# A two-part graph network on one core: layer-norm sums moved to ScalarE, the first map begun ahead of the tables, single offset loads, other product parts

## The chip, the cores and the metric

One Trainium2 chip, one of its NeuronCores. The metric is device time in microseconds (us) of one execution, lower is better. PE is TensorE (PEld its weight loads), DVE is VectorE, ACT is ScalarE, POOL is GpSimd, SP is SyncE; SP, ACT and POOL also issue DMAs.

## The reference

The input is a graph of N = 3125 nodes with 256 features and E = 53125 edges sorted by destination, 17 for each node on average. Everything is fp32.

```python
h = max(layernorm(x), 0)
# first network
h = h @ W_in + b_in
for l in range(3):
    pooled = segment_sum(edge_weight * h[dst], src) + h
    hid = relu(batchnorm(pooled @ W1[l] + b1[l]))
    h = relu(batchnorm(hid @ W2[l] + b2[l]))
x = x + h
# second network
h = max(layernorm(x), 0)
e = relu(edge_attr @ ee_w1 + ee_b1) @ ee_w2 + ee_b2     # self edges have edge_attr 0
agg = segment_sum(h[src] + e, dst)
out = x + layernorm(three dense layers of (1 + eps) * h + agg)
```

## The kernel before

The nodes stand in NB = 25 blocks of 128 rows. The sums over edges become dense products: a matrix A of edge weights (and later a matrix C of edge counts) lies in device memory, 3200 rows of 3128 columns; it is cleared by ACT's DMAs (`clear_rows`, L1020, and `clear_counts`, L1031), filled by POOL's scatters (`write_once`, L463; 416 for A, one after the other, then 416 for C), and read back by SP in 25 row blocks into five slots called `ring`, as the moving operand of PE's matmuls (L1473).

The program is one straight list for each engine, held together by semaphores. In order:

1. **Search** (L577 to L607). An index must be scattered once, with the sum of the weights of equal edges. DVE compares each edge's key with the next 39 (`compare`, `ewD`, steps i = 0 to 38), and PE sums the hits in banks 0 and 1 (`add_equal`, L1264). Between the steps DVE does three other jobs, by a dictionary named `between` (L573). DVE then finishes the tables `tbl` and `totD`, PE turns them (`turn_tables`, L1287, L1297, semaphore `turnA`), DVE copies them out (`take_table`, L609) and makes `keyC` (L616). With `tabA` POOL begins to scatter.
2. **First norm and first map.** DVE takes mean and variance of x's rows (`bn_stats` L621, `bn_aggr` L624), ACT the root (L1041), DVE reciprocal and shift (L626, L627). Then, block by block, ACT writes the normalized block (`first_norm`, L1045), PE turns it (`turn_input`, L1299), ACT copies it out as `hT` (L1056), PE multiplies by W_in (`map_input`, L1307), DVE adds b_in (L632, semaphore `win_done`). PE may be two blocks ahead of DVE.
3. **Edges** (PE L1326, ACT L1067, DVE L634). Each engine first reads a flag and branches. ACT then writes the self edges' part relu(ee_b1) into `S_T` (`own_edges`, L1059), which DVE's first step waits for (L635). The edge attributes come in NGR = 104 groups of 512 edges, by SP, four groups ahead (L367). For each group PE turns the attributes, ACT copies them (L1071), PE applies ee_w1 (L1346, L1350), ACT writes the high part (L1078), DVE the low part (`low_parts`, L646) and the one-hot rows of the destinations (`one_hots`, L639), and PE sums the edges of each destination (L1364). Two groups make a pair u: DVE adds the pair's banks (`pair_sum`, L656), PE turns the sum (L1374), and DVE adds it to `S_T` at a column that depends on the data (`add`, L665). That column must be in a register: `offsets(i)` (L668) loads four from the table `blkoff`. On DVE the groups run in a loop of eight groups an iteration (`body`, L674; 13 of them, the first and the last written out), and each iteration begins with the four offsets of the iteration before, of which it needs one, and its own four. ACT issues the clearing of A (a block every third group) and of C (from group 60, a block every second group) in between.
4. **First product** (L1449). It goes in parts of blocks, `PARTS` (L295): in each part PE takes the part's blocks against A's first 1536 columns (g = 0), then again against the rest (g = 1). ACT or DVE then adds the part to `PT`. `turn_tables` for C stands ahead of the second part. SP loads block k for g = 0 only when all scatters up to `last_scatter(k)` (L68), which is 17(k+1)+15 and at most 415, have landed (L409), and SP takes its loads in PE's order. A part exists so that early blocks can be used while later ones are still being scattered.
5. Two more products and dense layers with batch norms, then C's product and the three dense layers of the second network. Nothing of this is changed.

Of the kernel before, what the change touches and what calls it, by code (L numbers as in the profile page):

```python
# [8 lines left out]
ALU = mybir.AluOpType  # L9
ACT = mybir.ActivationFunctionType  # L10
AX = mybir.AxisListType
ds = bass.ds

P = 128
N = 3125
D = 256
# [79 lines left out]
def build(nc, t, out):  # L96
    with ExitStack() as ctx:
# [36 lines left out]
        part = put("part", [RP, 2, SC], st_at)  # L134
# [12 lines left out]
        eqC = put("eqC", [NR, 2, RE], pt_at + 23104)  # L147
        w2 = put("w2", [P, KH, HID], pt_at)
# [100 lines left out]
        mv = own("mv", [P, NB, 2])  # L249
        sd = own("sd", [P, NB])  # L250
# [44 lines left out]
        PARTS = ((0, 13), (13, 20), (20, NB))  # L295
# [199 lines left out]
        def _(dve):  # L495
# [77 lines left out]
            between = {6: check_order, 10: windows, 13: take_flag}  # L573
# [45 lines left out]
            dve.wait_ge(S["x_in"], 32)  # L619
            for b in range(NB):  # L620
                dve.bn_stats(st[:, b, :], x_nm[:, b, :]).then_inc(S["ln_var"], 1)  # L621
            dve.wait_ge(S["ln_var"], NB)
            for b in range(NB):
                dve.bn_aggr(mv[:, b, :], st[:, b, :]).then_inc(S["ln_var"], 1)  # L624
            dve.wait_ge(S["ln_sd"], 1)
            c(dve.reciprocal(rs[:, :], sd[:, :]))  # L626
            dve.scalar_tensor_tensor(nb[:, :], mv[:, :, 0], -1.0, rs[:, :], ALU.mult, ALU.mult).then_inc(S["ln_nb"], 1)  # L627

            dve.wait_ge(S["win_in"], 32)
            for b in range(NB):  # L630
                dve.wait_ge(S["w_mm"], b + 1)
                dve.tensor_tensor(h_nm[:, b, :], bank[2 + b % 2][:, 0:D], b_in[:, :], ALU.add).then_inc(S["win_done"], 1)  # L632

            def edges(ps_):  # L634
                dve.wait_ge(S["s_init"], 1 + 2 * DH)  # L635
# [32 lines left out]
                def offsets(i):  # L668
                    if isinstance(ps_, int):
                        return nc.values_load_multi_w_load_instructions(  # L670
                            blkoff[0:1, ds(i * 4, 4)], engines=[mybir.EngineType.DVE], min_val=0, max_val=WIN)[1]
                    return [ps_ * P] * 4

                def body(i, head, tail):  # L674

                    before = None if head else offsets(i - 1)[3]
                    offs = offsets(i)
                    for q in range(8):
                        low_parts(i * 8 + q, q % 2)
# [4 lines left out]
                        u = i * 4 + q // 2 - 1  # L684
                        if q % 2 == 0:
                            pair_sum(u, (q // 2 + 1) % 2)
                        else:
                            add(u, (q // 2 + 1) % 2, offs[q // 2 - 1] if q > 1 else before)
                    return offs
# [5 lines left out]
                offs = body(NGR // 8 - 1, False, True)  # L695
                pair_sum(NG2 - 1, (NG2 - 1) % 2)
                add(NG2 - 1, (NG2 - 1) % 2, offs[3])
# [316 lines left out]
        def _(act):  # L1014
# [23 lines left out]
            for b in range(FG):  # L1038
                clear_rows(b)
            act.wait_ge(S["ln_var"], 2 * NB)  # L1040
            act.activation(sd[:, :], mv[:, :, 1], ACT.Sqrt, bias=epsc[:, 0:1]).then_inc(S["ln_sd"], 1)  # L1041
# [9 lines left out]
            for b in range(NB):  # L1051
                if b + 2 < NB:
                    first_norm(b + 2)
                act.wait_ge(S["w_mm"], max(b - 2, 0))
                act.wait_ge(S["tr_mm"], b + 1)
                act.copy(hT[:, b % 3, :, :], bank[b % 2][:, 0:D].rearrange("p (m n) -> p m n", m=DH)  # L1056
                         ).then_inc(S["h0T"], 1)

            def own_edges():  # L1059

                act.wait_ge(S["vec_in"], 16 * (len(COLS) + len(mvec) + 3))
                for m in range(DH):
                    for c0, w in ((0, LDA), (LDA, NP - LDA)):
                        act.activation(S_T[:, m, c0:c0 + w], zt[:, 0:w], ACT.Relu,
                                       bias=vec["L1_gnn_ee_b1"][:, m:m + 1]).then_inc(S["s_init"], 1)
# [32 lines left out]
            with act.If(flag):  # L1098
# [5 lines left out]
                own_edges()  # L1104
                with act.Fori(0, NB) as pas:
                    edges(pas)
            with act.Else():
                act.wait_ge(S["tabA"], 2)
                own_edges()
# [520 lines left out]
```

## Time and profile before

| | |
|---|---|
| time, median of 3 runs | 2168.49 us (2166.54 to 2172.27) |
| the profiled execution, its own time | 2165.95 us |
| its span, first to last instruction | 2164.2 us |
| mean granted TensorE clock | 0.975 |
| busy: PE, PEld, DVE, ACT, POOL | 93%, 54%, 38%, 26%, 38% |

The span is one execution; what lies around it is 1.75 us. A row of a timeline begins with the start and the duration in us, and has in brackets how long the engine sat idle before it and what ended that. An engine's name with a q is its sequencer. An "x8" behind a row is the number of instructions that it stands for.

### The profile page before, as it was taken

To read this page: it belongs to the slowest core of one execution; us is meant where nothing else is said; L and a number is where in the kernel's file an instruction comes from. 1 tells how busy PE (TensorE), PEld (TensorE's weight loads), DVE (VectorE), ACT (ScalarE), POOL (GpSimd) and SP (SyncE) were. 2 spreads that over 40 slices of the span, in tenths; PEclk is the share of its full clock that TensorE was granted. 3 is DMA by queue.
4 is the path that set the end of the run, shared out by engine and by line. 5 is a ranking of instruction groups with operands and counts; after the bars stand their busy time and mean duration, and the time that the engine had idled before them with its cause. 6 is when DMAs were issued, how large, how long until landed. Compare 5 with 4: busy or idle time off the path is not lost.

```text
span 2164.2 us, 20266 instructions
## 1 busy us (share of the span) xinstructions
PE 2023.1 (93%) x7007; PEld 1169.1 (54%) x7007; DVE 822.0 (38%) x1570; ACT 564.8 (26%) x1039; POOL 818.5 (38%) x844
## 2 busy tenths in 40 slices
PE   6688999989999999999999999989989899999994
PEld 2366666644544544455544455458964354556673
DVE  8857777785011320000220000265430424535554
ACT  0164454410000240000330000442022533535451
POOL 0277777777777777777773000000000000000000
PEclk8899999999999999999999999989999999999998
DMA  8036668884454224444225444058820000000000
GB/s 268 11 115 214 211 232 301 311 327 155 150 149 149 89 61 149 152 153 156 74 74 146 149 152 150 0 198 277 316 76 0 0 0 8 5 8 10 8 9 14
DMA packets 108728, 271.90 MB, mean 126 GB/s; under 512 B 45775, under 2 KB 72990, under 8 KB 103251
## 3 DMA queue, kind: packets, MB, share of 16 engines
q1 hardware_dynamic: 67778, 189.79, 27.2%
q10 hardware_dynamic: 14224, 80.33, 9.8%
q0 software_dynamic: 26624, 0.48, 0.9%
q8 instruction: 58, 0.95, 0.2%
q14 instruction: 44, 0.35, 0.1%
HBM read 186.81 MB, written 83.70 MB: 125 GB/s over the span
## 4 chain that ended last, share of the span: by engine, by line
PE 90%; DVE 4%; issue 2%; ACT 2%; DMA 2%; SPq 0%; ACTq 0%; DVEq 0%
PE bank L1473 37%; PE bank L1561 16%; PE bank L1512 6%; PE bank L1441 6%; PE bank L1364 5%; PE bank L1350 4%; PE bank L1549 4%; PE bank L1582 4%; PE bank L1346 2%; PE bank L1271 2%; PE bank L1336 1%; PE bank L1312 1%; PE bank L1421 1%; DMA chunk<-in_edge_attr 1%; DMA ring<-C_d 1%
## 5 line engine op out<-in xcount | busy, mean ns | idle before, releaser
L1473 PE MATMUL bank<-ring,h_nm 128*128 128x512 f32 (+2 forms) x2100 | 798.7, 539 | 3.5 <-PE bank L1473 1.5
L1473 PEld LDWEIGHTS bank<-ring,h_nm 128*128 128x128 f32 x2100 | 394.7, 190 | 372.5 <-issue 199.4
L460 POOL DMA_INDIRECT A_d<-wS,idxA x416 | 417.7, 1004 | 214.6 <-issue 124.7
L460 POOL DMA_INDIRECT C_d<-cnt,idxC x416 | 398.3, 958 | 126.9 <-issue 126.5
L1561 PE MATMUL bank<-za,w 128*128 128x512 f32 (+2 forms) x896 | 341.2, 543 | 12.2 <-ACT za L1217 12.2
L1561 PEld LDWEIGHTS bank<-za,w 128*128 128x128 f32 x896 | 171.3, 192 | 180.1 <-issue 133.1
L646 DVE SCALAR_TENSOR_TENSOR emb<-bank,emb 128x512 fp32r<-128x512 f32 x208 | 133.9, 685 | 79.6 <-ACT emb L1078 58.4
L778 DVE BATCH_NORM_STATS2 bst<-HT 128x6 f32<-128x512 f32 (+2 forms) x42 | 26.3, 626 | 329.0 <-ACT HT L1118 329.0
L1155 ACT COPY PT<-bank 128x512 f32<-128x512 f32 (+2 forms) x28 | 14.9, 531 | 509.6 <-PE bank L1473 509.6
L1364 PE MATMUL bank<-emb,hot 128*128 128x512 f32 x416 | 124.9, 422 | 23.9 <-issue 23.1
L1078 ACT ACTIVATE emb<-bank 128x512 fp32r<-128x512 f32 x208 | 113.1, 596 | 108.2 <-PE bank L1350 108.2
L1512 PE MATMUL bank<-ring,h1hi 128*128 128x398 f32 (+1 forms) x350 | 131.4, 376 | 3.3 <-DMA ring<-C_d 2.9
L948 DVE TENSOR_TENSOR acc<-acc,sq 128x512 f32<-128x512 f32 (+2 forms) x84 | 52.4, 624 | 206.3 <-ACT sq L1201 206.1
L1512 PE MATMUL bank<-ring,h1lo 128*128 128x398 f32 (+1 forms) x350 | 128.6, 367 | 0.0
L1350 PE MATMUL bank<-ee,aT 64*128 64x256 f32 x832 | 110.5, 385 | 0.0
L827 DVE COPY h_nm<-bank 128x256 f32<-128x256 f32 (+1 forms) x50 | 21.1, 424 | 229.6 <-PE bank L1421 229.4
L1364 PEld LDWEIGHTS bank<-emb,hot 128*128 128x128 f32 x416 | 70.6, 189 | 69.0 <-issue 43.2
L1582 PE MATMUL bank<-w,zb 128*128 128x256 f32 (+1 forms) x400 | 91.2, 387 | 10.7 <-DVE y L966 6.9
L1582 PEld LDWEIGHTS bank<-w,zb 128*128 128x128 f32 (+1 forms) x400 | 75.1, 190 | 28.1 <-issue 8.5
L1350 PEld LDWEIGHTS bank<-ee,aT 64*128 64x128 f32 x832 | 81.9, 192 | 10.0
L1549 PE MATMUL bank<-S_T,w 128*128 128x512 f32 (+2 forms) x224 | 85.1, 538 | 1.6 <-DVE S_T L919 1.6
L1196 ACT ACTIVATE zb<-bank,mb 128x512 f32<-128x512 f32 (+2 forms) x56 | 35.2, 629 | 182.7 <-PE bank L1561 182.6
(188 smaller groups left out, 1892.0 us busy)
## 6 DMA issues: line engine op xcount, KB each, us to landing
ring<-A_d SPq DMA_DIRECT2D x75, 795.0 KB, 4.3
ring<-A_d SPq DMA_DIRECT2D x75, 768.0 KB, 4.3
C_d<-zt ACTq DMA_DIRECT2D x25, 1564.0 KB
ring<-C_d SPq DMA_DIRECT2D x25, 795.0 KB, 4.3
ring<-C_d SPq DMA_DIRECT2D x25, 768.0 KB, 4.1
chunk<-in_edge_attr SPq DMA_DIRECT2D x103, 128.0 KB
A_d<-wS,idxA POOLq DMA_INDIRECT x416
C_d<-cnt,idxC POOLq DMA_INDIRECT x416, 2.6
```

The source lines that it names most:

```text
L460: pool.indirect_dma_start(dram[:, :], bass.IndirectOffsetOnAxis(ap=idx[:, j:j + 1], axis=0), values[:, j:j + 1], None).then_inc(S[f"{name} ...
L646: dve.scalar_tensor_tensor(emb[:, slot, 2 * r:2 * r + 2, 1, :], bank[2 + 2 * slot + r][:, :].rearrange("p (j f) -> p j f", j=2), 0.0, emb[ ...
L948: dve.tensor_tensor(acc[s][:, 0:w], acc[s][:, 0:w], sq[:, oc % 2, 0:w], ALU.add).then_inc(S["m_acc"], 1)
L1078: act.activation(emb[:, g % 2, 2 * r:2 * r + 2, 0, :], bank[2 + 2 * (g % 2) + r][:, :].rearrange("p (j f) -> p j f", j=2), ACT.Relu).then_ ...
L1350: ins = pe.matmul(pair[h][:, r * D:r * D + D], aT[h * EA:h * EA + EA, g % 2, r, :], ee1[h * EA:h * EA + EA, :], start=False, stop=r == 1)
L1364: ins = pe.matmul(bank[6 + u % 2][:, :], hot[:, g % 2, j, :], emb[:, g % 2, j % 2 * 2 + j // 2, :, :].rearrange("p h f -> p (h f)"), start ...
L1441: ins = pe.matmul(bank[o_ % 8][:, 0:n], w[:, l, kk, m * P:m * P + P], src[:, kk, c0:c0 + n], start=kk == 0, stop=kk == DH - 1)
L1473: ins = pe.matmul(bank[q][:, 0:w], h_nm[:, k, m * P:m * P + P], ring[:, n_ % NSLOT, at:at + w], start=opens, stop=closes)
L1512: ins = pe.matmul(bank[q][:, 0:w], part_[:, k, m * P:m * P + P], ring[:, n_ % NSLOT, at:at + w].bitcast(F32R), start=k == 0 and h == 0, st ...
L1549: ins = pe.matmul(bank[n_ % CB][:, 0:w], w1[:, kk, oc * P:oc * P + P], S_T[:, kk, c0:c0 + w], start=kk == 0, stop=kk == DH - 1)
L1561: ins = pe.matmul(bank[n_ % CB][:, 0:w], w2[:, kk, oc * P:oc * P + P], za[:, kk, 0:w], start=kk == 0, stop=kk == KH - 1)
L1582: ins = pe.matmul(bank[6 + b % 2][0:r, 0:D], zb[p % 2][:, kk, at:at + r], w3[:, kk, :], start=kk == 0, stop=kk == KH - 1)
```

## The change

x's row sums move to ACT, in two passes over x (sum, then squares of the differences), which stand behind the clearing of A's first five blocks. DVE's step for reciprocal and shift moves into the search, ahead of the last product of its step 38. `own_edges` for S_T's second half goes behind the sums, for its first half in four pieces of 800 columns into ACT's loop of the first map. PE turns blocks 0 and 1 and maps block 0 ahead of `turn_tables`. Banks are exchanged accordingly (2, 3, 6, 7), and a table that is used only in a branch that these inputs do not take is moved. DVE loads one offset a pair, behind `pair_sum` and ahead of `low_parts` of odd groups. `PARTS` goes from 13, 7, 5 blocks to 13, 9, 3.

```diff
@@ -292,7 +294,7 @@
 
 
 
-        PARTS = ((0, 13), (13, 20), (20, NB))
+        PARTS = ((0, 13), (13, 22), (22, NB))
 
         def stream(product):
             n_ = product * 2 * NB
...
@@ -570,7 +572,13 @@
                 dve.tensor_scalar(general[:, :], bad[0:1, 0:1], float(RE - RESTE), None, ALU.is_gt
                                   ).then_inc(S["flag_done"], 1)
 
-            between = {6: check_order, 10: windows, 13: take_flag}
+            def norm_vectors():
+
+                dve.wait_ge(S["ln_sd"], 1)
+                c(dve.reciprocal(rs[:, :], sd[:, :]))
+                dve.scalar_tensor_tensor(nb[:, :], mu[:, :], -1.0, rs[:, :], ALU.mult, ALU.mult).then_inc(S["ln_nb"], 1)
+
+            between = {6: check_order, 10: windows, 13: take_flag, last: norm_vectors}
...
@@ -616,23 +624,13 @@
             c(dve.scalar_tensor_tensor(keyC[:, :], sH[:, inner], float(LDA), dH[:, inner], ALU.mult, ALU.add))
 
 
-            dve.wait_ge(S["x_in"], 32)
-            for b in range(NB):
-                dve.bn_stats(st[:, b, :], x_nm[:, b, :]).then_inc(S["ln_var"], 1)
-            dve.wait_ge(S["ln_var"], NB)
-            for b in range(NB):
-                dve.bn_aggr(mv[:, b, :], st[:, b, :]).then_inc(S["ln_var"], 1)
-            dve.wait_ge(S["ln_sd"], 1)
-            c(dve.reciprocal(rs[:, :], sd[:, :]))
-            dve.scalar_tensor_tensor(nb[:, :], mv[:, :, 0], -1.0, rs[:, :], ALU.mult, ALU.mult).then_inc(S["ln_nb"], 1)
-
             dve.wait_ge(S["win_in"], 32)
             for b in range(NB):
                 dve.wait_ge(S["w_mm"], b + 1)
-                dve.tensor_tensor(h_nm[:, b, :], bank[2 + b % 2][:, 0:D], b_in[:, :], ALU.add).then_inc(S["win_done"], 1)
+                dve.tensor_tensor(h_nm[:, b, :], bank[6 + b % 2][:, 0:D], b_in[:, :], ALU.add).then_inc(S["win_done"], 1)
 
             def edges(ps_):
-                dve.wait_ge(S["s_init"], 1 + 2 * DH)
+                dve.wait_ge(S["s_init"], 7)
 
                 def one_hots(g, slot):
                     dve.wait_ge(S["e_mm"], ps_ * NGR + g + 1)
...
@@ -665,36 +663,35 @@
                     dve.tensor_tensor(tgt, tgt, bank[1][:, 0:D].rearrange("p (m n) -> p m n", m=DH),
                                       ALU.add).then_inc(S["e_add"], 1)
 
-                def offsets(i):
+                def offset(u):
                     if isinstance(ps_, int):
                         return nc.values_load_multi_w_load_instructions(
-                            blkoff[0:1, ds(i * 4, 4)], engines=[mybir.EngineType.DVE], min_val=0, max_val=WIN)[1]
-                    return [ps_ * P] * 4
+                            blkoff[0:1, ds(u, 1)], engines=[mybir.EngineType.DVE], min_val=0, max_val=WIN)[1][0]
+                    return ps_ * P
 
                 def body(i, head, tail):
 
-                    before = None if head else offsets(i - 1)[3]
-                    offs = offsets(i)
                     for q in range(8):
+                        u = i * 4 + q // 2 - 1
+                        if q % 2 and not (head and q < 2):
+                            off = offset(u)
                         low_parts(i * 8 + q, q % 2)
                         if not tail or q < 7:
                             one_hots(i * 8 + q + 1, (q + 1) % 2)
                         if head and q < 2:
                             continue
-                        u = i * 4 + q // 2 - 1
                         if q % 2 == 0:
                             pair_sum(u, (q // 2 + 1) % 2)
                         else:
-                            add(u, (q // 2 + 1) % 2, offs[q // 2 - 1] if q > 1 else before)
-                    return offs
+                            add(u, (q // 2 + 1) % 2, off)
 
                 one_hots(0, 0)
                 body(0, True, False)
                 with dve.Fori(1, NGR // 8 - 1) as i:
                     body(i, False, False)
-                offs = body(NGR // 8 - 1, False, True)
+                body(NGR // 8 - 1, False, True)
                 pair_sum(NG2 - 1, (NG2 - 1) % 2)
-                add(NG2 - 1, (NG2 - 1) % 2, offs[3])
+                add(NG2 - 1, (NG2 - 1) % 2, offset(NG2 - 1))
 
             dve.wait_ge(S["flag_done"], 1)
             flag = dve.value_load(general[0:1, 0:1], min_val=0, max_val=1)
...
@@ -1037,8 +1034,26 @@
             act.wait_ge(S["x_in"], 32)
             for b in range(FG):
                 clear_rows(b)
+
+            for b in range(NB):
+                act.activation(h_nm[:, b, :], x_nm[:, b, :], ACT.Copy, scale=1.0 / D,
+                               accum_out=mu[:, b:b + 1]).then_inc(S["ln_var"], 1)
+            act.wait_ge(S["ln_var"], NB)
+            for b in range(NB):
+                act.activation(h_nm[:, b, :], x_nm[:, b, :], ACT.Square, scale=-1.0,
+                               bias=mu[:, b:b + 1], accum_out=ssq[:, b:b + 1]).then_inc(S["ln_var"], 1)
             act.wait_ge(S["ln_var"], 2 * NB)
-            act.activation(sd[:, :], mv[:, :, 1], ACT.Sqrt, bias=epsc[:, 0:1]).then_inc(S["ln_sd"], 1)
+            act.activation(sd[:, :], ssq[:, :], ACT.Sqrt, scale=1.0 / D, bias=epsc[:, 0:1]).then_inc(S["ln_sd"], 1)
+
+            def own_edges(m, c0, w):
+
+                act.activation(S_T[:, m, c0:c0 + w], zt[:, 0:w], ACT.Relu, bias=vec["L1_gnn_ee_b1"][:, m:m + 1]
+                               ).then_inc(S["s_init"], 1)
+
+
+            act.wait_ge(S["vec_in"], 16 * (len(COLS) + len(mvec) + 3))
+            own_edges(1, 0, LDA)
+            own_edges(1, LDA, NP - LDA)
             act.wait_ge(S["ln_nb"], 1)
...
@@ -1051,18 +1066,13 @@
             for b in range(NB):
                 if b + 2 < NB:
                     first_norm(b + 2)
+                if b in (4, 8, 12, 16):
+                    act.wait_ge(S["turnA"], 1)
+                    own_edges(0, (b // 4 - 1) * 800, 800)
                 act.wait_ge(S["w_mm"], max(b - 2, 0))
                 act.wait_ge(S["tr_mm"], b + 1)
-                act.copy(hT[:, b % 3, :, :], bank[b % 2][:, 0:D].rearrange("p (m n) -> p m n", m=DH)
+                act.copy(hT[:, b % 3, :, :], bank[2 + b % 2][:, 0:D].rearrange("p (m n) -> p m n", m=DH)
                          ).then_inc(S["h0T"], 1)
-
-            def own_edges():
-
-                act.wait_ge(S["vec_in"], 16 * (len(COLS) + len(mvec) + 3))
-                for m in range(DH):
-                    for c0, w in ((0, LDA), (LDA, NP - LDA)):
-                        act.activation(S_T[:, m, c0:c0 + w], zt[:, 0:w], ACT.Relu,
-                                       bias=vec["L1_gnn_ee_b1"][:, m:m + 1]).then_inc(S["s_init"], 1)
 
             def edges(ps_):
                 def turned(g):
...
@@ -1101,12 +1111,10 @@
                 for b in range(NB):
                     clear_counts(b)
                 act.wait_ge(S["brute_done"], E // KC + 2)
-                own_edges()
                 with act.Fori(0, NB) as pas:
                     edges(pas)
             with act.Else():
                 act.wait_ge(S["tabA"], 2)
-                own_edges()
                 edges(0)
 
             act.wait_ge(S["vec_in"], 16 * (len(COLS) + len(mvec) + 3))
...
@@ -1292,16 +1300,12 @@
                                            ident[0:NR, 0:NR])
                 ins.then_inc(S[name], 1)
 
-            pe.wait_ge(S["flag_done"], 1)
-            pe.wait_ge(S["dup_done"], 1)
-            turn_tables(4, tbl, totD, "turnA")
-
             def turn_input(b):
                 pe.wait_ge(S["h0"], b + 1)
                 if b >= 2:
                     pe.wait_ge(S["h0T"], b - 1)
                 for m in range(DH):
-                    ins = pe.transpose(bank[b % 2][:, m * P:m * P + P], h_nm[:, b, m * P:m * P + P], ident[:, :])
+                    ins = pe.transpose(bank[2 + b % 2][:, m * P:m * P + P], h_nm[:, b, m * P:m * P + P], ident[:, :])
                 ins.then_inc(S["tr_mm"], 1)
 
             def map_input(b):
...
@@ -1309,12 +1313,16 @@
                 if b >= 2:
                     pe.wait_ge(S["win_done"], b - 1)
                 for kk in range(DH):
-                    ins = pe.matmul(bank[2 + b % 2][:, 0:D], hT[:, b % 3, kk, :], W_in[:, kk, :], start=kk == 0,
+                    ins = pe.matmul(bank[6 + b % 2][:, 0:D], hT[:, b % 3, kk, :], W_in[:, kk, :], start=kk == 0,
                                     stop=kk == DH - 1)
                 ins.then_inc(S["w_mm"], 1)
 
             pe.wait_ge(S["win_in"], 32)
+            pe.wait_ge(S["flag_done"], 1)
             for b in range(NB + 1):
+                if b == 2:
+                    pe.wait_ge(S["dup_done"], 1)
+                    turn_tables(4, tbl, totD, "turnA")
                 if b < NB:
                     turn_input(b)
                 if b:
```

## Rows read from the trace of the kernel before

**Rows 1.** The chain that ended last, by engine (page, part 4)

```profile
PE 90%; DVE 4%; issue 2%; ACT 2%; DMA 2%; SPq 0%; ACTq 0%; DVEq 0%
```

**Rows 2.** The chain in order of time (start us, us, what): the first norm

```profile
87.61 8.28 DVE st L621 x25
...
95.90 1.77 DVE mv L624 x25
```

**Rows 3.** The same chain: stalls at DVE's loop, the first and last of 12

```profile
164.11 1.53 issue
...
432.28 4.33 issue
```

**Rows 4.** Windows: us, each engine's busy time, PEclk, DMA share, GB/s

```profile
420.00:432.00 12.00, 12.00 (x75) 8.39 (x76) 9.41 (x16) 6.68 (x15) 9.26 (x10) 1.00 0.93 336
142.26:164.20 21.94, 21.84 (x134) 15.24 (x134) 16.50 (x28) 11.69 (x25) 17.06 (x17) 1.00 0.74 263
```

**Rows 5.** DVE's timeline: reciprocal, shift, first and last (25th) addition of b_in

```profile
98.05 0.32 DVE L626 RECIPROCAL rs<-sd 128x25 f32<-128x25 f32 x1 [0.39 <-ACT sd L1041]
98.40 0.19 DVE L627 SCALAR_TENSOR_TENSOR nb<-mv,rs 128x25 f32<-128x25 f32 x1
102.72 0.42 DVE L632 TENSOR_TENSOR h_nm<-bank,b_in 128x256 f32<-128x256 f32 x1 [4.14 <-PE bank L1312]
...
128.70 0.42 DVE L632 TENSOR_TENSOR h_nm<-bank,b_in 128x256 f32<-128x256 f32 x1 [0.44 <-PE bank L1312]
```

**Rows 6.** Timeline of the edges' start, PE and ACT

```profile
133.51 0.48 PE L1336 MATMUL bank<-ident,chunk 128*128 128x128 f32 x2 [4.85 <-issue]
...
136.52 0.35 ACT L1071 COPY aT<-bank 128x256 f32<-128x256 f32 x1
...
137.01 0.66 PE L1336 MATMUL bank<-ident,chunk 128*128 128x128 f32 x2 [3.02 <-ACT aT L1071]
```

**Rows 7.** ACT's groups, 33 to 140 us: busy us, mean ns, idle before

```profile
L1046 ACT ACTIVATE h_nm<-x_nm,nb,rs 128x256 f32<-128x256 f32 x25 | 14.8, 600 | 0.6 <-DVE nb L627 0.6
...
L1064 ACT ACTIVATE S_T<-zt,v_L_gnn_ee_b 128x3128 f32<-128x3128 f32 x2 | 5.8, 2894 | 3.0 <-issue 3.0
L1041 ACT ACT_TABLE_LOAD x1 | 1.3, 1283 | 33.1 <-issue 33.1
```

**Rows 8.** DVE's timeline: products of the search's steps 37 and 38

```profile
77.28 1.39 DVE L594 TENSOR_TENSOR ewD<-eqD,wH 104x512 f32<-104x512 f32 x2
```

**Rows 9.** The offsets' line: ns min/median/max, first and last start

```profile
L670 DVEq FUSED_REGOPS  x111: 70/183/190, 137.1 to 433.1; - x111
...
L670 DVEq TENSOR_LOAD <-blkoff x25: 343/673/1100, 136.7 to 431.5; - x25
```

**Rows 10.** DVE's sequencer ahead of one pair_sum (columns as rows 9)

```profile
L655 DVEq EVENT_SEMAPHORE  x1: 21/21/21, 175.8 to 175.8; - x1
```

**Rows 11.** DVE's timeline of the same pair

```profile
176.78 0.68 DVE L656 TENSOR_REDUCE gsum<-bank 128x256 f32<-128x512 f32 x1
177.62 1.29 DVE L646 SCALAR_TENSOR_TENSOR emb<-bank,emb 128x512 fp32r<-128x512 f32 x2 [0.16 <-ACT emb L1078]
```

**Rows 12.** POOL's timeline: the one scatter of A that waited for A's clearing

```profile
180.72 0.95 POOL L460 DMA_INDIRECT A_d<-wS,idxA  x1 [4.60 <-DMA A_d<-zt]
```

**Rows 13.** Window, scatters of A alone: us, POOL busy, PEclk, DMA, GB/s

```profile
602.05:640.00 37.95, 25.85 (x27) 1.00 0.54 150
```

**Rows 14.** The chain in order of time: second part of product 0

```profile
602.13 36.09 PE bank L1473 x84
```

**Rows 15.** DMA issues: KB each, median us from issue to landing

```profile
ring<-A_d SPq DMA_DIRECT2D x75, 795.0 KB, 4.3
...
C_d<-cnt,idxC POOLq DMA_INDIRECT x416, 2.6
```

**Rows 16.** PE's timeline: its wait for the last edge attributes

```profile
450.94 0.54 PE L1336 MATMUL bank<-ident,chunk 128*128 128x128 f32 x2 [3.57 <-DMA chunk<-in_edge_attr]
```

**Rows 17.** The window around that wait (columns as rows 4)

```profile
447.00:462.00 15.00, 9.13 (x42) 5.57 (x40) 7.23 (x13) 2.79 (x6) 11.48 (x12) 0.87 1.03 405
```

More of the change, by code:

```diff
@@ L133, in build @@
         totD = put("totD", [NR, RE], st_at + 10752)
-        part = put("part", [RP, 2, SC], st_at)
         h_at = region(NB * D * 4)
@@ L147, in build @@
         eqC = put("eqC", [NR, 2, RE], pt_at + 23104)
+        part = put("part", [RP, 2, SC], pt_at + 27200)
         w2 = put("w2", [P, KH, HID], pt_at)
@@ L249, in build @@
         mv = own("mv", [P, NB, 2])
+        mu = own("mu", [P, NB])
+        ssq = own("ssq", [P, NB])
         sd = own("sd", [P, NB])
```

## The prediction

> **What bounds the kernel now.** I read the chain of work that ended last first. PE carries 90% of it [rows 1], so a stage is worth only what PE gets back there. In order of time the chain leaves PE in three places that the change touches.
>
> First, between the tables and the first map DVE is on the chain: 25 statistics from 87.61, then 25 aggregates [rows 2], then root, reciprocal and shift, norm, turn, map. DVE adds the first block's b_in only at 102.72 and the last at 128.70 [rows 5]. Second, at the edges' start PE turns the first attributes at 133.51, but the second only at 137.01, when ACT has copied the first; ACT's copy starts at 136.52, behind `own_edges` [rows 6]. Third, in the edges the chain shows a stall at each of the 12 borders of DVE's iterations of eight groups. The first is at 164.11, the last at 432.28 [rows 3].
>
> What is late next is not on that chain. POOL's scatters of A run one by one, and the first product may use a block only when its scatters have landed. At 602.05 there are 27 of 416 left [rows 13], and just then, at 602.13, the second part begins [rows 14].
>
> **The change part by part.** Times are against the profiled execution: 2165.95 us, 2.5 below the median of the three runs shown.
>
> *Sums on ACT.* DVE loses 50 small instructions and reciprocal and shift behind `keyC`. What is added is 50 ACT passes of 128x256 and a root. ACT is idle from 33.1 on, with its one table load behind it at 34.4 [rows 7]. The trace has no pass with a sum. A norm of the same shape takes 0.60 us [rows 7]; below, a sum could cost nothing more, above I allow twice, 1.2. I take 0.60: 34.4 + 50 x 0.60 = 64.4. DVE asks for the root ahead of step 38's product, which starts half way through the pair of products at 77.28, near 77.9 [rows 8]. So each pass may take 0.87 before anybody waits. The self edges' second half, 2.9 us [rows 7], fits in front of the norm as well. On DVE, reciprocal and shift now stand in the search: 98.05 to 98.59 [rows 5], so 0.55 later for the last product, PE's last sum, the tables, POOL's first scatter and everything behind.
>
> *First map ahead of the tables.* DVE is free for block 0 when it used to begin its statistics, 87.61, plus 0.55: 88.2. PE has turned two blocks and mapped one by then, in its wait for DVE's tables. The first addition moves from 102.72 to 88.2, 14.5 us. The pace behind it, 25.98 us for 24 blocks [rows 5], is PE's and ACT's and stays. Into ACT's loop come four pieces of 800 columns: 800/3128 of 2.894 [rows 7] is 0.74 each. Bounds for PE are 0 (ACT's slack takes them) and 4 x 0.74 = 3.0; ACT's norm and copy take 0.60 and some 0.35 [rows 6, 7] of 1.08 us a block, which leaves it little, so I take the middle, 1.5. Gain 13.0. PE's wait for the tables now has turn and map of blocks 1 and 2 queued behind it, but DVE itself comes to block 0 only after copying those tables out; ACT's wait for `turnA`, at block 4, is past by then. Moving banks and the unused table costs nothing.
>
> *`own_edges` away from the edges' start.* PE's second turn then waits only for its first, 0.48, and a copy, 0.35: from 133.51 that is 134.4 instead of 137.01. Gain 2.6, bounded by 0 and the 3.0 for which PE waited [rows 6]. The branch before it, 4.85 of idle [rows 6], stays.
>
> *Single offsets.* The 11 iterations from 164.11 to 432.28 take 268.2 [rows 3]; the eight groups of the first, written-out iteration, where nothing stalls, take 21.9 [rows 4]. So a border costs (268.2 - 11 x 21.94)/11 = 2.44 us, 12 borders 29.3. DVE's sequencer explains it: two loads of 0.67 and eight unpackings of 0.18 [rows 9] are 2.8 us with DVE's datapath empty. After the change there are 52 loads with one unpacking each, 0.86 at the median, 1.28 at the longest. Do they show? They stand behind the wait of `pair_sum`. The sequencer passes that wait at 175.8, while the engine starts `pair_sum` at 176.78 and the next `low_parts` at 177.62 [rows 10, 11]: the sequencer is 1.8 us ahead of the place where the load's time would be missed, more than 1.28. So I cost them at nothing, and the cover is that lead. If it is lost, the price is up to 52 x 1.28 = 66.6. Gain 29.3. The loads of attributes, four groups ahead, stay hidden: at 420 to 432, between two borders, PE already has its full pace with 336 GB/s moved [rows 4].
>
> Here a rule of the Trainium skill speaks against the change (*DMA: Bandwidth & Descriptors*, section *Latency and other measured facts*): a register load has a floor of about 0.6 us, and the compiler groups four to spread it. The trace has loads of 0.343 [rows 9], so the floor does not hold here. If nothing covered the loads, the page's price would give 52 x (0.60 + 0.18) = 40.6 us, and 2162 for the kernel.
>
> *Parts of 13, 9, 3.* The product's work is the same, and so is the number of evictions. But the second part now asks for blocks 20 and 21 in its first pass. Without that, the sum is 13.0 + 2.6 + 29.3 = 44.9, and the second part would start at 602.13 - 44.9 = 557.2. Block 21 is its ninth, due after 8 x 36.09/7 = 41.2 [rows 14], at 598.4. It needs scatters up to 17 x 22 + 15 = 389, whose issue is the first of the last 27, at 602.1 [rows 13]. That issue moves by +0.55 (tables), and by -4.3, because the one scatter that waited 4.60 for A's clearing [rows 12] finds it done when ACT's edges start 15 us earlier; POOL's other steps are not touched. So 598.4. It lands 2.6 later (the nearest row is C's scatters), then SP loads the block, 4.3 [rows 15]: 605.3. SP waits in order, so the loads of the second pass queue behind it, but they are short. PE waits 6.9 us and comes back with a lower clock: around a wait of 3.57 the granted clock was 0.87 over 15 us [rows 16, 17], which is 15 x 0.13 = 2.0 lost. Bounds: no wait at all if scatters gain 7 us more, 10 if the fill's 4.3 do not come back.
>
> **The sum:** 44.9 - 6.9 - 2.0 = 36.0, so 2165.95 - 36.0 = 2130 for a profiled execution, and 2131 with part of the 2.5 to the median. Since the scatters bind, small errors in the first three terms do not show: 9 us of them are given back at block 21.
>
> **The rivals.** (1) *The scatters don't bind* (POOL speeds up when the edges end earlier): all 44.9 stay, 2121. For it: no row says how much of POOL's step is DVE's or the DMAs' doing; against it: the same work is only moved.
>
> (2) *The sums on ACT are late.* At 1.2 us a pass they end at 94.4, 16.5 behind DVE's need; search, tables and scatters all move by that: 2130 + 16.5 = 2146.5. For it: no row has a sum; against it: it needs more than 0.87.
>
> (3) *The loop's branch, not the loads, makes the stalls.* Then only 15.6 come, and block 21 is in time: 2150. Against it: the stall at 164.11 stands at the loop's entry, where nothing jumps back [rows 3].
>
> (4) *The other side: single loads stand in DVE's path.* If each of the 52 blocks `low_parts` for its whole length, PE waits for every odd group. It decides from (29.3 + 15.6)/52 = 0.86 us a pair on, just the median load with its unpacking; at the longest load it is 66.6 - 44.9 = 21.7 slower, 2188. For it: the trace has no load behind `pair_sum`, and at the borders DVE did wait; against it: the lead of 1.8 us.
>
> **How the numbers follow.** Forecast 0.50, rival 1 0.20. A mixture toward rivals 2 and 3, loads that show in part or late sums, 2135 to 2150, 0.21. Rival 4 0.09, of which 0.05 is slower by over 0.3% (6.5 us, about what a measurement of this kernel tells from no change) and 0.04 within. So faster 0.91, same 0.04, slower 0.05. The range holds the forecast, rival 1 with 2 us for its own bounds, and the third case up to rival 2: 2119 to 2147.
>
> **What the profile after would show.** ACT's 50 passes between 34 and 65 us, and step 38's product on DVE without a wait longer than 0.6. The first addition of b_in at 88, the last near 116; PE's second turn 1 us behind its first. No stall of PE at the borders, with 22 us for each eight groups up to group 99, and 52 loads on DVE's sequencer. The product's second part starts near 557, and its block 21 waits some 7 us for SP, which waits for POOL; the third part has no wait. Wrong would be: a wait of DVE for ACT in the search (rival 2), `low_parts` of odd groups later than ACT's high part by more than 0.2 (rival 4), stalls that stay at the borders (rival 3), a second part without a wait (rival 1).

## The result and the profile after

The changed kernel takes 2138.28 us (median of 4 runs, 2135.45 to 2140.4) against 2167.51: ratio 0.9857, interval 0.9829 to 0.9885. Beside three experiments on one chip it was measured again: 0.9858 (0.9831 to 0.9885). It is faster, and 7 us slower than forecast.

The profiled execution takes 2135.45 us with a span of 2133.4, so 30.5 us less than before. Read in the order of the prediction. DVE's timeline in the search first: reciprocal and shift stand ahead of the last product and waited for nothing. Then the first two additions of b_in (one row for both) and the last, which answer to [rows 5].

```profile
77.47 0.30 DVE L578 RECIPROCAL rs<-sd 128x25 f32<-128x25 f32 x1
77.80 0.19 DVE L579 SCALAR_TENSOR_TENSOR nb<-mu,rs 128x25 f32<-128x25 f32 x1
...
86.78 0.76 DVE L630 TENSOR_TENSOR h_nm<-bank,b_in 128x256 f32<-128x256 f32 x2
...
112.79 0.42 DVE L630 TENSOR_TENSOR h_nm<-bank,b_in 128x256 f32<-128x256 f32 x1 [0.44 <-PE bank L1316]
```

ACT's groups from 33 to 118 us (columns as [rows 7]): a pass with a sum is two records, the pass and the read of the accumulator.

```profile
L1043 ACT ACTIVATE h_nm<-x_nm,mu 128x256 f32<-128x256 f32 x25 | 12.3, 493 | 0.0
L1039 ACT ACTIVATE h_nm<-x_nm 128x256 f32<-128x256 f32 x25 | 10.0, 401 | 0.0
...
L1039 ACT ACTIVATION_READ_ACCUMULATOR h_nm<-x_nm 128x1 f32 x25 | 4.7, 187 | 0.0
```

PE's timeline at the edges' start (as [rows 6]) and at their end (as [rows 16]), where the wait has grown from 3.57 to 5.99; behind it the product's start, which was at 461.91 before.

```profile
117.60 0.66 PE L1344 MATMUL bank<-ident,chunk 128*128 128x128 f32 x2 [4.85 <-issue]
118.86 0.66 PE L1344 MATMUL bank<-ident,chunk 128*128 128x128 f32 x2 [0.60 <-ACT aT L1081]
...
406.58 0.69 PE L1344 MATMUL bank<-ident,chunk 128*128 128x128 f32 x2 [5.99 <-DMA chunk<-in_edge_attr]
...
417.78 2.08 PE L1481 MATMUL bank<-ring,h_nm 128*128 128x512 f32 x2 [0.84 <-DVEq L747]
```

PE's group of the sums over edges, first of the kernel before (130 to 462 us), then of the kernel after (117 to 418 us). Of the 23.1 us that PE lost ahead of them without a releaser, at the loop's borders, nothing is left.

```profile
L1364 PE MATMUL bank<-emb,hot 128*128 128x512 f32 x416 | 124.9, 422 | 23.9 <-issue 23.1 <-DVE emb L646 0.8
```

```profile
L1372 PE MATMUL bank<-emb,hot 128*128 128x512 f32 x416 | 124.9, 422 | 0.8 <-DVE emb L644 0.8
```

The offsets' line, which answers to [rows 9]: 52 single loads, at the median 0.899.

```profile
L668 DVEq TENSOR_LOAD <-blkoff x52: 301/899/1196, 128.3 to 415.8; - x52
```

And the product. The chain of the kernel after, in order of time, leaves PE for a scatter and a load; PE's timeline has the wait, 8.57, and the window its granted clock.

```profile
602.12 2.14 DMA A_d<-wS,idxA
604.52 4.78 DMA ring<-A_d
609.35 8.17 PE bank L1481 x12
617.81 48.37 PE bank L1481 x144
...
699.41 21.23 PE bank L1449 x56
...
757.60 5.15 PE bank L1481 x12
```

```profile
609.35 2.93 PE L1481 MATMUL bank<-ring,h_nm 128*128 128x512 f32 x3 [8.57 <-DMA ring<-A_d]
...
600.00:615.00 15.00, 6.43 (x9) 2.51 (x8) 1.44 (x3) 0.00 (x0) 11.34 (x13) 0.66 0.65 240
```

At the product's start the gain is 461.91 - 417.78 = 44.1 us. Its 12 matmuls at 609.35 take 8.17, where the same 12 take 5.15 later in this chain. At the first linear map, 699.41 instead of 730.41, 31.0 are left. So 13.1 of 44.1 are given back inside the product.

And scatter 389, whose issue the prediction moved from 602.1 to 598.4, is issued at 602.12, though the wait of 4.60 for A's clearing [rows 12] is gone (POOL's waits for A's DMAs are 0.6 in all) and POOL starts 0.82 earlier (86.52 instead of 87.34). Something takes 5 us from POOL. Its timeline in the edges shows what: its steps, 1.26 us where nothing disturbs them, come in fours, with two longer ones. DVE's timeline of the same stretch stands behind it.

```profile
288.69 1.30 POOL L462 DMA_INDIRECT A_d<-wS,idxA  x1 [0.31 <-issue]
290.30 0.96 POOL L462 DMA_INDIRECT A_d<-wS,idxA  x1 [0.30 <-issue]
291.56 1.07 POOL L462 DMA_INDIRECT A_d<-wS,idxA  x1 [0.30 <-issue]
292.93 0.96 POOL L462 DMA_INDIRECT A_d<-wS,idxA  x1 [0.30 <-issue]
294.20 1.29 POOL L462 DMA_INDIRECT A_d<-wS,idxA  x1 [0.30 <-issue]
```

```profile
288.48 0.68 DVE L637 TENSOR_TENSOR hot<-iota,relT 128x512 fp32r<-128x512 f32 x1
289.08 0.68 DVE L654 TENSOR_REDUCE gsum<-bank 128x256 f32<-128x512 f32 x1
289.91 1.29 DVE L644 SCALAR_TENSOR_TENSOR emb<-bank,emb 128x512 fp32r<-128x512 f32 x2
291.12 0.68 DVE L637 TENSOR_TENSOR hot<-iota,relT 128x512 fp32r<-128x512 f32 x1
291.72 0.41 DVE L663 TENSOR_TENSOR S_T<-S_T,bank 128x256 f32 x1
```

The long scatters begin inside a `one_hots`, at 288.69 and 291.56, and end 0.83 us behind its end: 289.16 + 0.83 = 289.99 and 291.80 + 0.83 = 292.63. A scatter that begins inside `low_parts`, `pair_sum` or `add` has its 0.96. `one_hots` is the only one of the four whose two operands both lie in SBUF; the others have one in a PSUM bank. The Trainium skill has this in *SBUF — State Buffer*, section *SBUF: two separate sides*: VectorE and GpSimd share a pair of ports as an exclusive lock, and an instruction of VectorE with two SBUF inputs holds it against a GpSimd instruction that reads SBUF. The trace agrees, with up to 0.34 us a scatter.

Counting each scatter that begins inside a `one_hots` and adding what it takes over 0.956: 82 scatters and 16.2 us before, 96 and 21.3 after. The loop now has no stalls, so a pair takes 5.5 us (294.20 - 288.69). That is just four scatters with two hits, 4 x 1.262 + 0.34 + 0.11 = 5.50, and the two engines stay in step with two hits in each pair; before, every border shifted them. That is the 5.1 us: 602.10 - 0.82 - 4.3 + 5.1 = 602.1.

### The profile page after: what moved, and what is told of

Same layout as the page of the kernel before. It is cut to its first block, busy times and chain, and to the rows that moved or that the text cites. A ratio compares the mean times of both kernels' runs of the same rounds, so it can differ in the third digit from the quotient of the medians.

```text
span 2133.4 us, 20269 instructions
## 1 busy us (share of the span) xinstructions
PE 2023.4 (95%) x7007; PEld 1170.5 (55%) x7007; DVE 813.0 (38%) x1520; ACT 588.4 (28%) x1142; POOL 823.6 (39%) x844
## 4 chain that ended last, share of the span: by engine, by line
PE 68%; POOL 18%; issue 7%; DVE 4%; DMA 1%; ACT 1%; SPq 0%; DVEq 0%; POOLq 0%
PE bank L1481 29%; POOL A_d L462 18%; PE bank L1569 16%; PE bank L1520 6%; PE bank L1449 6%; PE bank L1557 4%; PE bank L1590 4%; PE bank L1279 2%; PE bank L1429 1%; DMA ring<-C_d 1%; DVE rstd L953 1%; PE bank L1580 0%; DMA A_d<-wS,idxA 0%; PE bank L1275 0%; DVE ewD L602 0%
## 5 line engine op out<-in xcount | busy, mean ns | idle before, releaser
L1481 PE MATMUL bank<-ring,h_nm 128*128 128x398 f32 (+2 forms) x2100 | 803.2, 541 | 12.3 <-DMA ring<-A_d 8.6
L462 POOL DMA_INDIRECT A_d<-wS,idxA x416 | 422.9, 1017 | 209.5 <-issue 125.9
```

The source lines that it names most:

```text
L462: pool.indirect_dma_start(dram[:, :], bass.IndirectOffsetOnAxis(ap=idx[:, j:j + 1], axis=0), values[:, j:j + 1], None).then_inc(S[f"{name} ...
L1481: ins = pe.matmul(bank[q][:, 0:w], h_nm[:, k, m * P:m * P + P], ring[:, n_ % NSLOT, at:at + w], start=opens, stop=closes)
```

## The experiments

**Whether block 21 holds the product up.** Parts of 13, 7, 5 and of 13, 8, 4 in the changed kernel.

```diff
-        PARTS = ((0, 13), (13, 22), (22, NB))
+        PARTS = ((0, 13), (13, 20), (20, NB))
```

> The changed kernel with the old parts of 13, 7, 5 blocks. Theory: the scatters of A bind only because the second part asks for block 21 in its first pass. From the product's start to its last block the kernel before takes 730.41 - 461.91 = 268.5 us, the changed one 699.41 - 417.78 = 281.6; with the old parts no block is late (block 19 needs scatter 355, issued near 566, and is due near 589), so 13.1 us come back and the time is about 2125. Rival: the scatters bind at any parts, or a later stage takes the gain back: then it stays at 2138.

```diff
+        PARTS = ((0, 13), (13, 21), (21, NB))
```

> The changed kernel with parts of 13, 8, 4 blocks: one block fewer in the second part. Theory: it is block 21 alone. In the changed kernel the load of block 20 was issued at 583.07 and takes 4.5, so it is there at 587.6; it is due at 558 + 7 x 5.15 = 594. So no wait either, 2125 as with 13, 7, 5. Rival: what costs is the size of the second part, block by block: then half way, near 2132.

Beside them ran the changed kernel itself.

> The changed kernel itself, as the measure for the three that run beside it on the same chip: near 2138 us, ratio to the kernel before 0.986. In its product PE waits 8.6 us at block 21 of the second part.

Measured against the kernel before: 2137.4 us, 0.9858 (0.9831 to 0.9885) for the changed kernel, whose trace has a wait of 10.06 at block 21 this time, 2130.5, 0.9829 (0.9802 to 0.9856) with 13, 7, 5, and 2121.3, 0.9783 (0.9756 to 0.981) with 13, 8, 4. The chain of the latter in the second part, with no DMA in it:

```profile
559.07 41.24 PE bank L1481 x96
600.30 0.29 issue
600.59 43.03 PE bank L1481 x128
```

Both products take 270.0 us, 11.6 less than the changed kernel's 281.6; so the wait at block 21 is what was lost, and one block fewer is enough. But 13, 7, 5 came out 5 us above the 2125 expected and 13, 8, 4 4 below, so the two were repeated together.

> The same kernel as in the experiment with parts 13, 7, 5, once more beside 13, 8, 4. In the first comparison it took 2130.5, against 2121.3 with 13, 8, 4, though both traces show a product of 270.0 us without a late block. Theory: the parts do not matter as long as no block is late, and the 9 us are the granted clock of those executions (0.976 to 0.978 against 0.979 to 0.981): the two are within 4 us this time. Rival: 13, 8, 4 is faster for itself: again 9 us apart.

> The same kernel as in the experiment with parts 13, 8, 4, once more. Theory: within 4 us of 13, 7, 5, near 2125. Rival: again 9 us faster than it.

This time 2128.1, 0.9826 (0.9801 to 0.9851), and 2126.0, 0.9813 (0.9788 to 0.9838): 2 us apart, inside the intervals. So that one of the two is better for itself is not shown, and neither is that the 9 us were the clock.

Behind the product the executions differ by themselves. From the first linear map to the end the two traces of the changed kernel take 2133.4 - 699.41 = 1434.0 and 2139.6 - 700.15 = 1439.4, the two with 13, 7, 5 take 2127.8 - 689.28 = 1438.5 and 2126.1 - 690.30 = 1435.8. So a difference of some 5 us between two traces says nothing about the parts there. One such place, where PE's granted clock is 0.83 in one and 1.00 in the other, 13, 7, 5 first (its times are 10 us earlier):

```profile
1060.00:1070.00 10.00, 7.79 (x18) 3.56 (x19) 2.02 (x6) 9.21 (x14) 7.56 (x9) 0.83 0.02 0
```

```profile
1070.00:1080.00 10.00, 7.74 (x23) 3.74 (x23) 2.59 (x7) 9.21 (x14) 7.56 (x9) 1.00 0.11 14
```

Why it falls there was not found.

**Whether `one_hots` holds the scatters up.** The parts stay 13, 9, 3.

```diff
-                    dve.tensor_tensor(hot[:, slot, :, :], iota[:, :].unsqueeze(1).to_broadcast([P, GT, P]),
-                                      relT[:, :, ds(g, 1)].to_broadcast([P, GT, P]), ALU.is_equal
-                                      ).then_inc(S["e_hot"], 1)
+                    for j in range(GT):
+                        ins = dve.tensor_scalar(hot[:, slot, j, :], iota[:, :], relT[:, j, ds(g, 1)], None, ALU.is_equal)
+                    ins.then_inc(S["e_hot"], 1)
```

> The changed kernel, parts 13, 9, 3, with one_hots written as four compares of 128 columns of iota with one number for each partition, in place of one compare of two tiles of 512 columns. Theory: a scatter that begins while one_hots runs waits for its end (96 of the 416 scatters, 21 us in all), and that is why scatter 389 was issued at 602. With one tile as operand in place of two the scatters go at their free pace of 1.262 us, scatter 389 is issued near 580, block 21 is there by 590, due at 598: no wait, 2125. The four pieces may take 0.40 us longer than the one before DVE's slack of 0.79 us a pair is gone. Rival: the DMAs of the edges slow the scatters, or a compare with one tile blocks them just as long: then 389 stays near 602 and the time at 2138 or, with longer pieces, above.

2123.9 us, 0.9796 (0.9768 to 0.9824). Scatter 389 is issued at 582.85, 19 us earlier; no load is waited for in the second part. In windows of the scatters alone (us, POOL busy, clock, DMA, GB/s), the changed kernel first, a step in the edges is busy 217.51/206 = 1.056 us against 212.93/221 = 0.963:

```profile
120.00:400.00 280.00, 217.51 (x206) 0.99 0.80 280
```

```profile
120.00:400.00 280.00, 212.93 (x221) 0.99 0.80 280
```

```profile
582.85 0.96 POOL L462 DMA_INDIRECT A_d<-wS,idxA  x1 [0.30 <-issue]
```

DMA share and GB/s are the same, so the DMAs were not the cause. But the pieces are not without effect. Some 80 scatters begin inside the four pieces and lose 2.1 us together, none more than 0.11. One of them, with the four pieces (one row) in which it begins:

```profile
294.61 0.86 DVE L638 TENSOR_SCALAR hot<-iota,relT 128x128 fp32r<-128x128 f32 x4
...
295.29 1.01 POOL L462 DMA_INDIRECT A_d<-wS,idxA  x1 [0.30 <-issue]
```

It ends 0.83 behind the last piece's end (294.61 + 0.86 + 0.83 = 296.30), just as a scatter did behind the whole compare. So a piece with one tile can still hold a scatter that begins in it, only for less time. The run changes two things at once, the operands and the length of an instruction, and which of them helps is not separated: no run has one compare of 512 columns with one tile, or four with two.

The four pieces take 0.86 to 1.03 where one took 0.68, and DVE's slack covers most of it: from the first addition of b_in to the product 419.92 - 86.95 = 333.0, in the changed kernel 417.78 - 86.78 = 331.0.

**Whether the loads or the branch made the stalls.** The kernel before with the single offsets alone (the diff's `offset` and `body`).

> The kernel before with the single offsets alone. The prediction's term: 12 borders of 2.44 us go, 29.3 us, and the loads show nowhere: the edges end 29.3 us earlier, near 432.6, the old parts have no late block, and the time is 2167.5 - 29.3 = 2138. Rival: the loop's branch makes the stalls: the time stays at 2167.

2142.6 us, 0.9893 (0.9859 to 0.9928). PE's loss ahead of the sums is 0.3 instead of 23.1, and the product starts at 431.72, 30.2 earlier: from PE's second turn to that of the last group but one it is 444.36 - 137.01 = 307.4 before and 415.46 - 136.86 = 278.6 here, and the rest is a shorter wait for the last attributes. The loop is the same, so the branch is not the cause. The time is 4.6 above the 2138 expected: of the 30.2, 28.8 are left at the first linear map (701.62 instead of 730.41), and the four executions range from 2138.15 to 2148.43. With the stalls gone 98 scatters begin inside a `one_hots` and lose 22.8 us, so the extra hits come with the offsets and not with the rest of the change.

```profile
L1363 PE MATMUL bank<-emb,hot 128*128 128x512 f32 x416 | 124.9, 422 | 1.1 <-DVE emb L646 0.9 <-issue 0.3
...
L1335 PE MATMUL bank<-ident,chunk 128*128 128x128 f32 x208 | 40.5, 277 | 9.5 <-issue 4.8 <-ACT aT L1070 2.9 <-DMA chunk<-in_edge_attr 1.7
```

**What the loads' cover is.** The changed kernel with parts 13, 7, 5 and two, then one useless load more a pair; one execution each.

```diff
+                            offset(u)
+                            offset(u)
                             off = offset(u)
```

> The changed kernel with the old parts, and each pair loads its offset three times (two loads serve nothing). It measures the cover of the loads. A load takes 0.9 us at the median, three 2.7. By the lead of 1.8 us that DVE's sequencer has, 0.9 a pair show, of which DVE's own slack of 0.79 a pair takes most: the edges grow by some 5 us. If the lead is only what was left at the loop's border in the kernel before (2.8 us of sequencer work cost 2.44, so 0.36), it is (2.7 - 0.36 - 0.79) x 52 = 81 us. If loads cost nothing at all, 0.

> The changed kernel with the old parts, and each pair loads its offset twice. With three loads the edges were 30.7 us longer, 0.59 a pair, and DVE stood idle 1.2 to 2.0 us ahead of low_parts. Theory: the sequencer's lead covers about one load, and DVE's slack of 0.79 a pair most of a second: the edges stay within 5 us of the 331.2 from the first addition of b_in to the product's start. Rival: every load past the first costs the same, 0.3 a pair: 15 us longer.

With three loads 2159.7 us: from the first addition of b_in to the product 448.93 - 87.03 = 361.9, against 419.30 - 88.08 = 331.2 with one. With two, 2127.1 us and 418.44 - 88.35 = 330.1.

By that the second load would be free, but the end of the edges hides its price: PE's wait for the last attributes is 5.98 with one load, 0.62 with two, and gone with three. From PE's second turn to that of the last group but one, which leaves this wait out, it is 399.01 - 120.19 = 278.8 with one load, 404.05 - 120.47 = 283.6 with two and 432.66 - 119.20 = 313.5 with three. PE's groups of the sums over edges show the same in their idle time, one, two and three loads:

```profile
L1372 PE MATMUL bank<-emb,hot 128*128 128x512 f32 x416 | 125.0, 422 | 0.8 <-DVE emb L644 0.8
```

```profile
L1373 PE MATMUL bank<-emb,hot 128*128 128x512 f32 x416 | 123.9, 419 | 5.6 <-DVE emb L644 4.4
```

```profile
L1374 PE MATMUL bank<-emb,hot 128*128 128x512 f32 x416 | 124.5, 421 | 37.1 <-DVE emb L644 37.0
```

DVE's groups in the edges, three loads first, then two: its idle time ahead of `low_parts` that no engine caused is 47.0 us, 0.9 for each pair, then 0.3 in all.

```profile
L644 DVE SCALAR_TENSOR_TENSOR emb<-bank,emb 128x512 fp32r<-128x512 f32 x208 | 133.8, 685 | 87.0 <-issue 47.0 <-ACT emb L1090 40.0
```

```profile
L644 DVE SCALAR_TENSOR_TENSOR emb<-bank,emb 128x512 fp32r<-128x512 f32 x208 | 133.9, 686 | 54.4 <-ACT emb L1089 53.9 <-issue 0.3
```

So one load a pair is free, the second costs 4.8 us, 0.09 a pair, and the third 29.9 more, 0.57 a pair. The lead of 1.8 us by which the prediction costed the loads is about the right size: two loads of 0.9 fill it, and with their unpacking they are just over it. The 5 us expected for two more loads were too few, because the third's idle 0.9 is not taken out of DVE's slack: the time in which DVE waited for ACT shrinks only from 53.9 to 40.0, by 13.9, and 46.7 - 13.9 = 32.8 is near the 29.9.

The run with two loads also tests the step that DVE and POOL keep. A pair takes 5.6 us in it instead of 5.5, also without stalls at the borders; only 49 scatters begin inside a `one_hots`, they lose 9.6 us, and scatter 389 is issued at 592.00. With three loads and 6.2 a pair it is 53, in the nine executions at 5.5 with the whole compare 95 to 102. So the hits go with the pace of 5.5, and not with the loss of the stalls alone.

**What the first map's start is worth.** The changed kernel with parts 13, 7, 5 and the tables turned ahead of block 0; then also with the sums back on DVE behind `keyC`; one execution each.

```diff
+            pe.wait_ge(S["dup_done"], 1)
+            turn_tables(4, tbl, totD, "turnA")
             for b in range(NB + 1):
-                if b == 2:
-                    pe.wait_ge(S["dup_done"], 1)
-                    turn_tables(4, tbl, totD, "turnA")
```

> The changed kernel with the old parts, and PE turns the tables first, then blocks 0 and 1. It tells what beginning the map ahead is worth by itself, beside the sums on ACT. Theory: almost nothing. DVE copies the tables out until 86.7, and meanwhile PE turns a block (0.5), ACT copies it (0.35), PE maps it (0.9): the first addition of b_in comes 1 to 2 us later than 86.78, the 24 others at the same 26.0 us, and the edges end 1 to 2 us later than 417.8. Rival: the map ahead carries several us of the 14, because PE works with its slow clock after the wait for DVE's tables: 3 us or more.

> The changed kernel with the old parts, the tables turned first, and x's sums back on DVE behind keyC. Beside the run with the tables turned first alone (first addition of b_in at 88.67, product from 420.88) it tells what the sums on ACT are worth. Theory: 25 statistics, 25 aggregates, root, reciprocal and shift stand on the path again: the first addition comes at 102.7 as before, and PE's clock falls in the longer wait, so the product starts 13 to 14 us later, near 434. Rival: own_edges and the order of turns carry the gain: less than 8 us later.

2128.7 and 2145.0 us. With the tables first the additions of b_in run from 88.67 to 115.54, 1.9 and 2.8 later than in the changed kernel, and the product starts at 420.88, 3.1 later, of which 1.0 came with the tables (first scatter at 87.49 instead of 86.52). A part of that is not the order's doing: the last step of the search (`totD`) starts at 83.06 instead of 82.85, and in other executions of the same code as late as 84.95. Counted from that step, the last addition comes 115.54 - 83.06 = 32.5 after it instead of 112.79 - 82.85 = 29.9, so 2.5 later. With the sums on DVE it starts at 437.51, 16.6 later, of which 1.6 are a later search in that execution (first scatter at 89.08 instead of 87.49): 15.0 for the sums. The windows around the wait show a second part of both prices, PE's granted clock: the changed kernel, tables first, sums on DVE.

```profile
82.00:92.00 10.00, 6.88 (x42) 5.90 (x43) 5.94 (x12) 5.20 (x11) 4.26 (x5) 1.00 0.01 0
```

```profile
82.00:92.00 10.00, 8.02 (x35) 6.72 (x36) 5.12 (x9) 4.29 (x10) 3.59 (x4) 0.66 0.01 0
```

```profile
85.00:95.00 10.00, 1.62 (x8) 1.33 (x8) 8.16 (x22) 0.00 (x0) 4.70 (x5) 0.51 0.01 0
```

PE at 0.5 is at 1.2 GHz, behind a stretch in which it had waited for DVE's tables. Where it has two blocks to turn and one to map ahead of the tables it keeps 2.4. PE turns the tables in 0.93 us there, in 1.62 in the kernel before and in both of these runs. So the map's early start is worth some 2.5 us, between the 1 to 2 of the theory and the 3 of the rival, and by the clock, as the rival said.

**Whether the parts cost anything by themselves.** The kernel before with 13, 9, 3.

> The kernel before with the parts of 13, 9, 3 blocks alone. The second part starts at 602.1, its block 21 is due 41 us later, at 643, and its last scatter was issued at 602.1 and lands with the load by 609: no wait, so the parts change nothing, 2167. Rival: the parts have a price of their own at the borders (evictions of another size of part): some us to either side.

2166.9 us, 1.0002 (0.9986 to 1.0018): nothing. The new parts lose time only where the edges end early enough for block 21 to be late.

## Why the prediction was right, and where not

The time lies in the range, and the likeliest case is the one that came: faster, with PE waiting at block 21. The gain at the product's start was forecast at 44.9 and measured at 44.1. That these agree so well is in part luck: the first map brought 2.9 more than its 13.0, and 3.7 less came elsewhere. Point by point:

- *Sums on ACT*: no wait, as said. A pass was costed at 0.60; it is 0.40 (sum) and 0.49 (squares), the 0.19 of the read hidden in them. Rival 2 is out. By the last experiment the sums are worth 15.0 alone.
- *First map*: the first addition moved by 15.9 instead of 14.5, since the tables came 0.8 earlier, not 0.55 later: PE was at full clock when it turned them (1.00 in the window 82 to 92 above; 0.93 us instead of 1.62). The 0.55 itself cannot be read, since the search's end moves by up to 2.1 us between executions of the same code. The pieces of `own_edges` were costed at 1.5 and cost nothing here (112.79 - 86.78 = 26.01, before 25.98).
- *`own_edges`*: 2.6 forecast. PE's second turn follows the first by 1.26 instead of 3.50: 2.2.
- *Single offsets*: 29.3 forecast. From PE's second turn to that of the last group but one it is (444.36 - 137.01) - (397.57 - 118.86) = 28.6. Rivals 3 and 4 fell with the runs on the loads. The price that the prediction set beside it from the Trainium skill (*DMA: Bandwidth & Descriptors*, section *Latency and other measured facts*: a floor of some 0.6 us a load) is not paid: the shortest load is 0.301, and one a pair costs PE nothing, though its median is 0.899.
- *Left out*: PE's wait for the last attributes grew by 2.4. It is 5.7 to 6.6 in most of the experiments, 1.7 with the single offsets alone, 0.6 with two loads a pair, and 0.9 in the kernel before with other parts, which is the same program up to there. SP issues the last of these attributes 7.4 us ahead of PE's turn of the group before, in the kernel before (436.94) as in the one after (390.16), and loads five blocks of A right behind them; PE has them 14.0 and 16.4 us after the issue, 11.0 with two loads a pair. Why that time varies stays open.
- *Parts*: this term was mis-sized: 8.9 forecast, 13.1 measured. The step that failed is "POOL's other steps are not touched", on which the issue of scatter 389 at 598.4 rested. The edges' new pace cost POOL 5.1 us by `one_hots`, which took back the 4.3 of the clearing. So PE waited 8.57 instead of 6.9. The clock afterwards was costed at 2.0; the 12 matmuls behind the wait took 3.0 more, and the remaining 1.5 of the 13.1 stand at the product's start, by PE's granted clock there. Two windows, after and before:

```profile
417.80:460.00 42.20, 42.20 (x92) 18.57 (x93) 40.94 (x64) 0.00 (x0) 32.53 (x32) 0.93 0.65 211
```

```profile
462.00:505.00 43.00, 43.00 (x97) 19.06 (x98) 41.81 (x65) 0.00 (x0) 33.26 (x33) 0.97 0.67 237
```

42.2 x 0.07 - 43 x 0.03 = 1.7, about those 1.5.

So 44.1 - 13.1 = 31.0 instead of 36.0, and 0.5 less at the end. That is 5.5 of the 7 us; the rest is the profiled execution, which lies 2.8 below the median of its kernel where 1 was allowed.

Rival 1 (scatters that don't bind, 2121) is what the kernel becomes when block 21 is in time: 2124 with the `one_hots` in pieces, 2121 and 2126 with 13, 8, 4, 2130 and 2128 with 13, 7, 5. All of these are faster than both kernels.

## What to carry to other kernels

When one engine's stalls are removed, look at which engine now runs in step with another: a fixed pace can lock a slow partner into being hit in every round, and a pace 0.1 us longer for each pair halved the hits here. Where a part size decides how early data is asked for, choose it for the pace after the change, not before. A register load in an engine's stream was free here as long as it fit into the lead of its sequencer at that place, which two rows of the trace show. And compare a stage without the wait that ends it: the wait for the last attributes hid what the second load cost.

## What was not expected of the hardware

An instruction of VectorE with both operands in SBUF delayed GpSimd's scatters that began during it, by 0.11 or 0.34 us each in the steady loop, 21.3 us over 96 scatters; in four pieces, with one tile and a number for each partition as operands, some 80 scatters began in it and lost 2.1 us together. An ACT pass of 128x256 with a sum as its by-product took 0.40 with constant scale and 0.49 with a shift from a vector, less than the norm's pass of the same shape without a sum but with scale and shift from vectors, 0.60; the read of the sum, 0.19, did not delay the next pass. What the same pass takes without a sum no run shows.
